# A two-layer Perceiver block on eight cores: broadcast row sums in the norms, one fused add, and moved products

### What does this kernel compute?

```python
def layernorm(x):                       # six times
    m = mean(x); v = var(x)
    return (x - m) / sqrt(v + 1e-5)

# layer 0, feed-forward, weights rounded to fp8 values
fuse = silu((n @ gate_w) * gate_scale) * ((n @ up_w) * up_scale)
x = x + (fuse @ down_w) * down_scale

# layer 1, cross attention: 16 heads of 32, keys from 64 rows of ctx (c64)
q = layernorm(x) @ Wq.T
k, v = split(c64 @ Wkv_expand.T)
p = softmax(mask(q_h @ k_h.T / sqrt(32)))
x = x + concat_h(p @ v_h) @ Wout.T
```

### What does the change do?

The stationary operand of the mean product is now `ln_s`, the row sums, read by broadcast, and the moving one `fold_d`, a scaled identity made once; `ones`, `ln_d` and its semaphore go. The add into `x` and its row sums behind the feed-forward net become one instruction. The key expansion moves behind the net's last product, where it replaces five idle products; the value expansion moves behind the scores. The 18 idle products of the softmax become three groups of 4 with waits between, and 4 become 3. The third hidden product goes ahead of the second split, with two `fhr` buffers. The queries are copied without `rs`, which becomes the scale of the exponential.

```diff
-    ones = at("ones", [P, P], 1)
-    ln_d = at("ln_d", [P, T], 2)
+    fold_d = at("fold_d", [P, T], 2)
...
-    fhr = at("fhr", [P, 4, T], 177)
+    fhr = [at(f"fhr{i}", [P, 4, T], (177, 186)[i]) for i in range(2)]
@@ layer_norm
-        dve.tensor_scalar(ln_d, fold, ln_s, -1.0 / D, ALU.mult, ALU.mult).then_inc(S["mu_ready"], 1)
@@ ln_turn
-        pe.wait_ge(S["mu_ready"], i + 1)
         for h in range(2):
-            mm(pe, ps[...], ones, ln_d.unsqueeze(1).to_broadcast([P, 2, T]), False, True).then_inc(S["xnT_full"], 1)
+            mm(pe, ps[...], ln_s.to_broadcast([P, P]), fold_d.unsqueeze(1).to_broadcast([P, 2, T]), False, True).then_inc(S["xnT_full"], 1)
@@ gpsimd
-        pool.memset(ones, 1.0).then_inc(S["ones_filled"], 1)
@@ tensor
-        pe.wait_ge(S["ones_filled"], 1)
+        pe.wait_ge(S["fold_ready"], 1)
...
-        pe.wait_ge(S["xw_loaded"], 48)
-        pe.wait_ge(S["small_loaded"], 16 * 6)
-        for k in range(4):
-            ins = mm(pe, ps[:, 5, k * T:(k + 1) * T], xkv[:, 0, k * P:(k + 1) * P], c64T, True, True)
-        ins.then_inc(S["xkv_full"], 1)
         ln_turn(pe, 2)
-        for s in range(2):
-            ins = mm(pe, ps[side[s], 6, 0:256], c64T, xkv[:, 1, s * 256:(s + 1) * 256], True, True)
-        ins.then_inc(S["xkv_full"], 1)
...
         down0(2)
-        keep_warm(pe, 3, 5)
-        keep_warm(pe, 2, 5)
+        pe.wait_ge(S["xw_loaded"], 48)
+        pe.wait_ge(S["small_loaded"], 16 * 6)
+        for k in range(4):
+            ins = mm(pe, ps[:, 5, k * T:(k + 1) * T], xkv[:, 0, k * P:(k + 1) * P], c64T, True, True)
+        ins.then_inc(S["xkv_full"], 1)
         ln_turn(pe, 3)
...
-        pe.wait_ge(S["xkv_ready"], 2)
         scores1(pe, 0, ...)
+        for s in range(2):
+            ins = mm(pe, ps[side[s], 0, 0:256], c64T, xkv[:, 1, s * 256:(s + 1) * 256], True, True)
+        ins.then_inc(S["xkv_full"], 1)
         residual(pe, 1, True)
-        keep_warm(pe, 18, 3)
+        keep_warm(pe, 4, 3)
+        pe.wait_ge(S["mx_ready"], 1)
+        keep_warm(pe, 4, 3)
+        pe.wait_ge(S["me_ready"], 1)
+        keep_warm(pe, 4, 3)
         turn1(pe, 0, 2)
-        keep_warm(pe, 4, 3)
+        keep_warm(pe, 3, 3)
         pe.wait_ge(S["mT_ready"], 1)
+        pe.wait_ge(S["xkv_ready"], 2)
@@ scalar
-        act.wait_ge(S["xkv_full"], 1)
-        act.mul(xkT..., ps[:, 5, 0:256], SC1).then_inc(S["xkv_ready"], 1)
         silu_table(act)
-        act.wait_ge(S["xkv_full"], 2)
-        act.copy(xv, ps[:, 6, 0:256]).then_inc(S["xkv_ready"], 1)
...
+        act.wait_ge(S["xkv_full"], 1)
+        act.mul(xkT..., ps[:, 5, 0:256], SC1).then_inc(S["xkv_ready"], 1)
         xnT_rest(act, 3)
         act.wait_ge(S["xq_full"], 1)
-        act.wait_ge(S["rs_ready"], 4)
-        act.activation(xq, ps[:, 3, 0:256], ACT.Copy, scale=rs).then_inc(S["xq_ready"], 1)
+        act.copy(xq, ps[:, 3, 0:256]).then_inc(S["xq_ready"], 1)
         act.wait_ge(S["xqT_full"], 1)
         act.copy(xqT..., ps[:, 1, 0:256]).then_inc(S["xqT_ready"], 1)
-        exp1(act, 0, 1.0)
+        act.wait_ge(S["xkv_full"], 2)
+        act.copy(xv, ps[:, 0, 0:256]).then_inc(S["xkv_ready"], 1)
+        act.wait_ge(S["rs_ready"], 4)
+        exp1(act, 0, rs)
@@ vector
+        dve.tensor_scalar(fold_d, fold, -1.0 / D, None, ALU.mult).then_inc(S["fold_ready"], 1)
         layer_norm(dve, 0)
...
         hidden_scaled(2)
+        hidden_product(2)
         hidden_rest(1)
-        hidden_product(2)
         hidden_rest(2)
...
-        link(dve.tensor_tensor(x, fy, x, ALU.add))
-        dve.tensor_reduce(ln_s, x, AX.X, ALU.add).then_inc(S["x_ready"], 1)
+        dve.tensor_tensor_reduce(x, fy, x, 1.0, 0.0, ALU.add, ALU.add, ln_s).then_inc(S["x_ready"], 1)
         layer_norm(dve, 3)
```

More of the change, by code:

```diff
@@ L230, in perceiver @@
              "xw_loaded gb_loaded fds_loaded bo_loaded hA_loaded hu_loaded hg_loaded hd_loaded y_out "
-             "ones_filled x_ready mu_ready rs_ready xnT_full xnT_ready xnT_both dve_step idle_filled cleared fx_lead "
+             "fold_ready x_ready rs_ready xnT_full xnT_ready xnT_both dve_step idle_filled cleared fx_lead "
              "q_full q_copied qT_full qT_ready qb_full qb_used qr_added qrT_full qrT_ready qrd_full qrd_ready qabs_full qabs_lead qabs_ready kv_part "
@@ L300, in ln_turn @@
                       start=h == 0 or rest_bank[i] > 0, stop=True, skip_group_check=True)
-        pe.wait_ge(S["mu_ready"], i + 1)
         for h in range(2):
-            mm(pe, ps[:, (0, rest_bank[i])[h], h * P:(h + 1) * P], ones, ln_d.unsqueeze(1).to_broadcast([P, 2, T]), False, True).then_inc(S["xnT_full"], 1)
+            mm(pe, ps[:, (0, rest_bank[i])[h], h * P:(h + 1) * P], ln_s.to_broadcast([P, P]), fold_d.unsqueeze(1).to_broadcast([P, 2, T]), False, True).then_inc(S["xnT_full"], 1)
     def xnT_rest(act, i):
@@ L1198, in _ @@
         act.copy(fx[:, 0], ps[:, 0, 0:NC * T].rearrange("p (c t) -> p c t", t=T)).then_inc(S["fx_lead"], 1)
-        act.wait_ge(S["xkv_full"], 1)
-        act.mul(xkT.rearrange("p k t -> p (k t)"), ps[:, 5, 0:256], SC1).then_inc(S["xkv_ready"], 1)
         silu_table(act)
-        act.wait_ge(S["xkv_full"], 2)
-        act.copy(xv, ps[:, 6, 0:256]).then_inc(S["xkv_ready"], 1)
         for n in range(N0):
@@ L1211, in _ @@
             act.copy(fhT[:, 0, 4 * n:4 * n + 4, :], ps[:, gt_bank(n), 0:4 * T].rearrange("p (i t) -> p i t", t=T)).then_inc(S["fh_lead"], 1)
+        act.wait_ge(S["xkv_full"], 1)
+        act.mul(xkT.rearrange("p k t -> p (k t)"), ps[:, 5, 0:256], SC1).then_inc(S["xkv_ready"], 1)
         xnT_rest(act, 3)
         act.wait_ge(S["xq_full"], 1)
-        act.wait_ge(S["rs_ready"], 4)
-        act.activation(xq, ps[:, 3, 0:256], ACT.Copy, scale=rs).then_inc(S["xq_ready"], 1)
+        act.copy(xq, ps[:, 3, 0:256]).then_inc(S["xq_ready"], 1)
         act.wait_ge(S["xqT_full"], 1)
         act.copy(xqT.rearrange("p b r -> p (b r)"), ps[:, 1, 0:256]).then_inc(S["xqT_ready"], 1)
-        exp1(act, 0, 1.0)
+        act.wait_ge(S["xkv_full"], 2)
+        act.copy(xv, ps[:, 0, 0:256]).then_inc(S["xkv_ready"], 1)
+        act.wait_ge(S["rs_ready"], 4)
+        exp1(act, 0, rs)
         turn1_copy(act, 0, 2)
@@ L1436, in hidden_rest @@
             blk = slice(4 * n, 4 * n + 4)
-            link(dve.tensor_tensor(fhr, ps[:, gt_bank(n), 0:4 * T].rearrange("p (i t) -> p i t", t=T), fhT[:, 0, blk, :], ALU.subtract))
-            dve.tensor_copy(fhT[:, 1, blk, :], fhr).then_inc(S["fh_ready"], 1)
+            link(dve.tensor_tensor(fhr[n % 2], ps[:, gt_bank(n), 0:4 * T].rearrange("p (i t) -> p i t", t=T), fhT[:, 0, blk, :], ALU.subtract))
+            dve.tensor_copy(fhT[:, 1, blk, :], fhr[n % 2]).then_inc(S["fh_ready"], 1)
             dve.wait_ge(S["fh_ready"], 2 * n + 1)
-            dve.tensor_tensor(fhT[:, 2, blk, :], fhr, fhT[:, 1, blk, :], ALU.subtract).then_inc(S["fh_ready"], 1)
+            dve.tensor_tensor(fhT[:, 2, blk, :], fhr[n % 2], fhT[:, 1, blk, :], ALU.subtract).then_inc(S["fh_ready"], 1)
         hidden_scaled(0)
```

### What does the profiler show before the change?

How to read it: one execution, slowest core, us unless ns; L and a number is a source line. 1 busy time by engine, 2 the same in 40 slices (tenths; PEclk the granted TensorE clock), 3 DMA queues, 4 the chain that set the end, 5 groups by cost and what they waited for, 6 DMA issues and landing times.

```text
span 241.3 us, 4043 instructions; the slowest of 8 cores (237.4 to 241.3 us)
## 1 busy us (share of the span) xinstructions
PE 217.5 (90%) x1648; PEld 158.0 (66%) x1648; DVE 143.9 (60%) x322; ACT 93.3 (39%) x203; POOL 7.1 (3%) x14
## 2 busy tenths in 40 slices
PE   8668699798897999999989899888999989999994
PEld 8325685567895898898845575667843344877462
DVE  1316926656599999999967977764151135237300
ACT  3011143158848777875631643204112113012320
POOL 1000000131000000000000000000000010000000
PEclk9999979999999999999999999997999999999999
DMA  6999999899999999090438999999999999930000
GB/s 159 302 328 324 332 344 315 279 304 301 250 341 330 341 353 338 39 340 11 174 91 242 301 225 297 382 348 331 329 336 262 385 321 287 281 157 0 0 3 22
DMA packets 8462, 60.96 MB, mean 253 GB/s; under 512 B 1764, under 2 KB 2532, under 8 KB 5500
## 3 DMA queue, kind: packets, MB, share of 16 engines
q1 hardware_dynamic: 8364, 60.64, 77.7%
q10 hardware_dynamic: 80, 0.07, 0.1%
HBM read 60.57 MB, written 0.13 MB: 252 GB/s over the span
## 4 chain that ended last, share of the span: by engine, by line
PE 73%; DVE 9%; DMA 9%; ACT 3%; SPq 3%; issue 2%; DVEq 0%; ACTq 0%
PE ps L250 63%; DMA wkr<-in_wkr 9%; PE ps L369 4%; DVE fw L470 1%; DVE fw_q L471 1%; PE ps L980 1%; DVE aE L1391 1%; DVE a_st L1386 1%; DVE s_st L1293 1%; PE ps L299 1%; ACT ET L434 1%; PE ps L723 1%; PE ps L760 1%; ACT Ex L1119 1%; PE ps L905 1%
## 5 line engine op out<-in xcount | busy, mean ns | idle before, releaser
L250 PE MATMUL ps<-kv,ET 128*128 128x128 f32 x208 | 26.9, 275 | 0.0
L250 PEld LDWEIGHTS ps<-kv,ET 128*128 128x128 f32 x208 | 25.3, 192 | 0.0
L434 ACT COPY ET<-ps 128x512 f32<-128x512 f32 (+2 forms) x32 | 16.8, 536 | 14.2 <-PE ps L369 12.3
L471 DVE TENSOR_TENSOR fw_q<-fw,fr_m 128x1024 bf16<-128x1024 f32 x17 | 20.8, 1225 | 0.6
L470 DVE TENSOR_TENSOR fw<-fw,fr_m 128x1024 f32<-128x1024 f32 x17 | 20.8, 1225 | 0.6
L1119 ACT ACTIVATE Ex<-ps,s_st 128x804 f32<-128x804 f32 (+2 forms) x24 | 16.7, 708 | 6.7 <-DVE s_st L1296 6.6
L460 ACT ACTIVATE fr_m<-fw 128x1024 bf16<-128x1024 f32 x18 | 19.2, 1064 | 0.0
L369 PE MATMUL ps<-head,Ex 128*128 128x128 f32 x104 | 16.5, 276 | 2.2 <-ACT ET L434 1.6
L1293 DVE TENSOR_REDUCE s_st<-ps 128x1 f32<-128x804 f32 (+2 forms) x24 | 15.7, 703 | 3.0 <-PE ps L250 2.9
L250 PE MATMUL ps<-head 128*128 128x128 f32 x114 | 17.0, 301 | 0.0
L250 PEld LDWEIGHTS ps<-head 128*128 128x128 f32 x114 | 15.4, 211 | 1.9 <-issue 1.7
(11 more groups left out here) (235 smaller groups left out, 388.4 us busy)
## 6 DMA issues: line engine op xcount, KB each, us to landing
wq<-in_wq SPq DMA_DIRECT2D x4, 1024.0 KB, 16.5
wo<-in_wo SPq DMA_DIRECT2D x2, 2048.0 KB, 24.3
gwv<-in_gwv SPq DMA_DIRECT2D x2, 2048.0 KB, 19.7
gwk<-in_gwk SPq DMA_DIRECT2D x2, 2048.0 KB, 14.8
gwo<-in_gwo SPq DMA_DIRECT2D x2, 2048.0 KB, 25.3
kcq<-in_kcq SPq DMA_DIRECT2D x2, 1536.0 KB, 19.3
fw<-in_fgate SPq DMA_DIRECT2D x1, 3072.0 KB, 13.7
fw<-in_fup SPq DMA_DIRECT2D x1, 3072.0 KB, 22.0
```

The costliest lines, as they stand in the source:

```text
L250: return pe.matmul(o, lhsT, rhs, start=first, stop=last, skip_group_check=True)
L434: act.copy(ET[:, 4 * k:4 * k + w, :].rearrange("p j r -> p (j r)"), ps[:, 4 + n % 2, 0:w * P]).then_inc(S["et_ready"], 1)
L471: dve.tensor_tensor(fw_q[:, d // NFD, d % NFD, :], pair_of(fw, d), mark, ALU.subtract).then_inc(S["fr_whole"], 1)
```

### How long did it take before?

| | before |
|---|---|
| time, median of 3 (lowest to highest) | 251.66 us (242.7 to 252.59) |
| time of the profiled execution, its span | 243.09 us, 241.3 us |
| granted clock of the eight cores in it | 0.977 to 1.0 |
| PE busy, DVE busy, ACT busy | 217.5, 143.9, 93.3 us |
| chain that ended last | PE 73%, DVE 9%, DMA 9%, ACT 3% |
| DMA | 60.96 MB, mean 253 GB/s |

### Did it help?

New time over old: 0.9925, so faster.

| | before | after |
|---|---|---|
| median of 22 runs each | 243.81 us | 241.94 us |
| ratio after to before, undisturbed runs | 1 | 0.9925 (95%: 0.9904 to 0.9947) |
| profiled execution, its span | 243.09, 241.3 us | 241.67, 239.9 us |

The kernel is 0.75% faster, about 1.8 us of 243; more than half of the 3.2 us forecast is there. The 251.66 us that stood for before was the median of three runs, two of which had one die disturbed; over 22 runs it is 243.81, and the ratio leaves such runs out.

The account below looks back on a forecast made before the run. TensorE was taken to bound the kernel where the change acts, with the chain of waits through it from 139 to 178 us. Terms summed to 3.4 us, less 0.1 or 0.2: from 242.7 to 239.5 us, range 237 to 248.5.

Parts of the forecast that it names:

- The unscaled queries: Cross attention: the query copy no longer waits for rs, saving 0.55 us, and 0.1 for a plain copy.
- Moving the key products off the third norm: Third norm: its turn could start once x was summed, without waiting for the key products on PE; saves 0.3 us.
- The third product ahead of the second split: Feed-forward net: the third hidden product goes before the three-step split; saves 0.55 us, the split still arriving in time.
- the fused add with row sums: Add into x behind the feed-forward net: drops one pass of 0.42 us and its link, saving 0.45 us.
- The one idle product less: Behind the softmax's idle products: one idle product fewer gives 0.15 us.
- The 18 idle products in three groups: Cross attention softmax: 4+4+4 tied to its steps let the transposes start at about 169.85, saving 1.3 us, the largest term.
- The clock as the way to the slower side: Softmax pauses keep 1.2 GHz into output projection and first head products; 7 us lost, 247; slower by over 2%: 0.04.
- The norm's new operands: Norms: save nothing, since ln_d was made while PE turned x and the two transposes set the pace.

### Why was the prediction half right?

**Main cause.** The change made the kernel 0.75% faster (0.9904 to 0.9947), about 1.8 us, and not the 3.2 us forecast, because it put ScalarE's table load of 1.28 us onto the critical chain of the cross attention. The unscaled queries brought a second wait, for the norm's factor `rs`, in between the value copy and the exponential; with it the wait for the maxima came to stand in front of the load, which before had run beside the scores. With that one wait moved ahead of the value copy, the stretch from the fourth norm to the fifth fell from 16.34 to 15.00 us on every core, and the kernel's ratio from 0.9925 to 0.9873 (0.9825 to 0.9920), 3.1 us below before; the intervals of the two ratios just overlap, so the 1.34 us is shown for the stretch and likely for the kernel. The prediction put the load at nothing: it did not name it. The Trainium skill, "ScalarE: Activation LUTs", "What ACT_TABLE_LOAD costs", gives about 1283 ns for a load; this trace has 1.28 us, and agrees. The drain of about 1380 ns that the same section adds does not show here: the exponential started 0.01 us behind the load.

**Where 239.5 us came from.** The forecast was a gain of 3.2 us taken from 242.7, the fastest of three runs. Over 22 runs the kernel before took 243.81 us, so of the 2.4 us between 239.5 and the measured 241.94 1.1 is the starting point and 1.3 the gain.

**Moving the key products off the third norm, 0.3 forecast.** Right. The stretch from the second norm to the third fell by 0.42 us, of which 0.12 is the norm's operands.

**The third product ahead of the second split, 0.55, and the fused add with row sums, 0.45.** Right: from the start of the feed-forward products to the third turn of hidden channels 11.29 us became 10.70, and from the scaling to the next norm's turn 1.40 became 0.95. The whole stretch fell from 17.31 to 16.33 us. These terms are read from the timelines; neither edit was run alone. The one idle product less, 0.15 forecast, is read likewise: from the transposes of the probabilities to the fifth norm's turn 5.28 us became 5.14.

**The unscaled queries, 0.65.** Right in what was counted: from the query products' start to the scores 3.95 us became 3.32. What was left out is the load, and 0.09 us by which the exponential grew when it took the scale (0.72 in place of 0.63). With the scaling put back, the stretch was 15.54 us, shorter than the 16.34 of the full change.

**The 18 idle products in three groups, 1.3.** Beside the load that was left out, this is the step that failed: with the groups, "the transposes start at about 169.85", 1.3 us earlier than on the slowest core before. It failed twice. On every core of the changed kernel the transposes of the probabilities start 6.77 us behind the scores' start, where that core had 6.65 before, since the load stood in the way. And the overrun of 1.3 us was read from one core, at a granted clock of 0.72; the four cores at full clock had none (18 products in 4.18 us, not 5.81, done before the probabilities). With the groups put alone into the kernel of before, cores at full clock stayed at 15.80 us, while the two cores whose clock fell had 15.80 and 15.96 in place of 17.05: for such cores the 1.3 was about right (1.1 to 1.25), for the others there was nothing to save. With the load out of the way and the 18 back in one run, the stretch was 15.12 us against 15.00: at full clock the groups are worth 0.12 us, not 1.3.

**The clock as the way to the slower side.** It went the other way. The prediction feared that pauses between the groups would let TensorE stay at its 1.2 GHz level. The pauses came, 0.35 and 0.93 us on the slowest core, and the clock stayed at 1.00 on all eight. In the profiles, the clock fell in this softmax only where, ahead of the scores, TensorE had waited 1.10 us for the scaled query copy: on 4 of 8 cores before, on 2 of 8 with the groups alone, on 2 of 8 with the scaling put back. In the five kernels where that pause was 0.47 us (unscaled queries) or filled with idle products (0.23 us), it fell on none of 40 cores. So the shorter pause, which the prediction counted as a mere 0.65, goes with a clock that stays up as well. That did not by itself win the 1.25 us that a fallen clock had cost: with the groups alone all but 0.16 of it went though the clock still fell on two cores, and with the pause alone filled all of it went though the 18 idle products stayed. The change has both, and these runs do not divide the gain between them. Nor is the count as firm as it sounds: it comes from one profiled execution of each kernel, and the two kernels with the old operands and with the filled pause ran on another chip than the other experiments, with no profile of a kernel with the long pause beside them. The Trainium skill, "TensorE: Matmul & The Clock Gate", "What's actually happening", describes a gate that follows how busy the engine has been; these counts agree. The falls behind the softmax, in the head products, are of another kind: a granted clock of 0.81 in stretches of 3 us with TensorE busy throughout, against 0.50 in the softmax. In which cores it falls, these runs do not tell, and the kernel with the filled pause showed no gain in time (0.9991, 0.9966 to 1.0017), so an effect of the pause on the kernel's time is not shown.

**The norm's new operands, "save nothing".** Wrong, in a small way: with the old ones put back every stretch grew by 0.12 us (17.44 to 17.56, 16.33 to 16.45, 16.34 to 16.46, and 37.93 to 38.05 on the two cores that kept their clock there; 0.1 from the sixth norm to the end): some 0.6 us in all. The step that failed is "ln_d was made while PE turned x, and the two transposes set the pace there". The wait for `ln_d` stood ahead of the weight load of the mean products too, and held it until 0.29 us behind the start of the turn; without the wait it starts at 0.17. At the third norm of the kernel before, where the key products held the turn back until `ln_d` was done, the old operands had lost nothing (products of 0.61 us, as with the new ones), so against the kernel before the change wins the 0.12 at the other norms alone, about 0.4 us.

**The sum.** A core at full clock gained 0.30 (key products) + 0.59 and 0.45 (feed-forward net) + 0.63 (queries) + 0.14 (idle product) + about 0.4 (norms), less 0.09 for the longer exponential and 1.34 for the load: 1.1 us. One at the lower level gained 2.3. With the load moved back those are 2.4 and 3.7, around the 3.2 that had been forecast; that the kernel then lay 3.1 us below before is in part luck, since at full clock the forecast's largest term is absent and the norms gave 0.4 that it had put at nothing.

### What carries over to other kernels?

Before adding a wait ahead of an activation that changes ScalarE's table, look where the load stands and which wait stands before it; put waits that are long fulfilled ahead of the instruction before. Read the length of a run of idle products together with the granted clock, and on all cores: in this kernel the overrun of 1.3 us at the lower level was none at full clock. A wait ahead of a product also holds back the product's weight load: an operand that is ready before the product is due can still be late for the load. Where the slowest core changes from profile to profile, compare intervals between fixed points on every core, not absolute times.

### What did the runs show of the hardware?

- A 1.10 us pause of TensorE ahead of the scores goes with a fallen clock on 8 of 24 cores, one of 0.23 or 0.47 us on none of 40 (one profiled execution of each kernel, two chips). Which cores it falls on stays open.
- The granted clock also goes down with TensorE busy throughout: 0.87 and 0.92 over 180 to 186 and 186 to 192 us on a core whose PE was busy 6.00 of 6.00 us in both. In stretches of 3 us the level there is 0.81, in the softmax 0.50. The fall to 0.81 showed in the profiles of two kernels, both from the second chip.
- ScalarE's load of the exponential's table starts behind a wait that stands in the queue ahead of it (stretch of 16.34 us), and runs beside other engines' work where only the exponential itself waits (15.00 us).
- A wait ahead of a product delays its weight load too: loaded from 0.29 us behind the turn's start with the wait, from 0.17 without.
- An exponential whose scale is a column of values took 0.72 us for 128x512, with a constant scale 0.63.
- The fused add and sum takes 0.42 us, as the plain add does, and a read of the sum of 0.08 us that overlaps it.
